# A router, eight experts and a latent attention: the first half's gates and key/value products in another order, four raw experts, and nine low halves of weights on VectorE instead of GpSimd

### What is the reference?

```python
x = x + jnp.tanh(g_xattn[0]) * _L0_xattn_ref(_layernorm(x), ctx_512, ctx_512)
x = x + jnp.tanh(g_ffn[0]) * _L0_ffn_ref(_layernorm(x), router_w, router_b, expert_w, expert_b, out_w, out_b)
x = x + jnp.tanh(g_xattn[1]) * _L1_xattn_ref(_layernorm(x), ctx_512, Wq, Wkv_expand, Wout)
x = x + jnp.tanh(g_ffn[1]) * _L1_ffn_ref(_layernorm(x), w_gate_up, w_down)

def _L0_ffn_ref(x, ...):                      # per core: x is 256 x 512
    router_probs = softmax(x @ router_w + router_b)          # 8 experts
    top_k_probs, top_k_indices = jax.lax.top_k(router_probs, 2)
    onehot = one_hot(top_k_indices, 8); gates = einsum('bsk,bske->bse', top_k_probs, onehot)
    expert_out = gelu(einsum('bsh,ehd->ebsd', x, expert_w) + expert_b)   # all 8 experts, 512 x 512 each
    combined = einsum('bse,ebsd->bsd', gates, expert_out)
    return combined @ out_w + out_b

def _L1_xattn_ref(q, latent_kv, Wq, Wkv_expand, Wout):
    qp = q @ Wq.T
    k, v = jnp.split(latent_kv @ Wkv_expand.T, 2, axis=-1)    # does not depend on x
    ...
    return out @ Wout.T
```

### What does the change do?

`RAW0` goes from 3 to 4. The gates of the first half are computed inside steps 12 and 14 and not after the last step. The products of keys and values (`k` 0, `k` 1, `v` 0, `v` 1) and the turned keys move to later and single places between the experts, and so do the VectorE and ScalarE calls that empty them. GpSimd keeps the low halves of pieces 0 to 7; pieces 10, 12, 14, 18, 22, 24, 36, 38 and 40 go to VectorE.

```diff
-RAW0 = 3
+RAW0 = 4
...
-           + [("k", 0), ("k", 1), ("expert", 0, 6), ("v", 0), ("v", 1), ("expert", 0, 7)]
-           + [("route", 1), ("expert", 1, 0), ("keys1", 0), ("mix", 0), ("expert", 1, 1), ("keys1", 1), ("expert", 1, 2),
-              ("keys1", 2), ("q", 0), ("keys1", 3)]
+           + [("k", 0), ("expert", 0, 6), ("k", 1), ("expert", 0, 7), ("v", 0)]
+           + [("route", 1), ("expert", 1, 0), ("v", 1), ("mix", 0), ("expert", 1, 1), ("keys1", 0), ("expert", 1, 2),
+              ("keys1", 1), ("q", 0), ("keys1", 2), ("keys1", 3)]
...
-    POOL_LO = {0, 1, 2, 3, 4, 5, 6, 7, 10, 12, 14, 18, 22, 24, 36, 38, 40}
+    POOL_LO = {0, 1, 2, 3, 4, 5, 6, 7}
...
-    for i, ns in ((0, (0,)), (1, (1,)), (3, (2,)), (5, (3,)), (7, (4,)), (10, (5,)), (11, (6,)), (12, (7,)), (13, (8,)),
-                  (14, (9, 10)), (15, (11, 12))):
+    for i, ns in ((0, (0,)), (1, (1,)), (3, (2,)), (5, (3,)), (7, (4,)), (10, (5,)), (11, (6, 7)), (12, (8,)), (13, (9,)),
+                  (14, (10,)), (15, (11,))):
         split_at(("step", i), *ns)
+    split_at(("expert", 0, 3), 12)
...
         # ScalarE
-            half_difference(0)
-            for e in range(RAW0):
-                raw_gelu(0, e)
-            gelu(0, 3)
+                if i == FIRST_EXPERT + 1:
+                    half_difference(0)
             o0_out(3)
...
+            splits("expert", 0, 3)
+            for e in range(RAW0):
+                raw_gelu(0, e)
             splits("expert", 0, 4)
             gelu(0, 4)
             splits("expert", 0, 5)
             gelu(0, 5)
-            for c in range(ST):
-                act.wait_ge(kst1_const, 1)
-                product_high(("k", c), ...)
+            act.wait_ge(kst1_const, 1)
+            product_high(("k", 0), ...)
+            gelu(0, 6)
             hid_out(3)
-            gelu(0, 6)
-            for c in range(ST):
-                act.wait_ge(vst1_const, 1)
-                product_high(("v", c), ...)
+            product_high(("k", 1), ...)
             splits("expert", 0, 6)
             gelu(0, 7)
+            product_high(("v", 0), ...)
             com_out(("mix", 0))
             half_difference(1)
             gelu(1, 0)
+            product_high(("v", 1), ...)
...
         # VectorE
                 if i == FIRST_EXPERT:
                     logits(0)
+                    gates_a(0)
                 splits("step", i)
-            gates_a(0)
-            gates_b(0)
+                if i == FIRST_EXPERT + 2:
+                    gates_b(0)
+            splits("expert", 0, 3)
             accumulate(0, 0)
+            accumulate(0, 1)
             splits("expert", 0, 4)
-            accumulate(0, 1)
-            accumulate(0, 2)
             add_attention0(3)
             statistics(3)
+            accumulate(0, 2)
             normalise(3)
+            accumulate(0, 3)
             splits("expert", 0, 5)
-            accumulate(0, 3)
             accumulate(0, 4)
             accumulate(0, 5)
-            for c in range(ST):
-   ...
+            keys_low(0)
             hid_low(3)
             accumulate(0, 6)
-            for c in range(ST):
-                product_low(("v", c), ...)
+            keys_low(1)
             splits("expert", 0, 6)
             accumulate(0, 7)
+            values_low(0)
             logits(1)
             gates_a(1)
             com_low(("mix", 0))
-            keys1_out(0)
             gates_b(1)
+            values_low(1)
...
         # TensorE
             expert(0, 5)
-            for c in range(ST):
-                kv("k", c)
+            kv("k", 0)
+            expert(0, 6)
+            kv("k", 1)
             turn_rows(("hid", 3))
-            expert(0, 6)
-            for c in range(ST):
-                kv("v", c)
             expert(0, 7)
+            kv("v", 0)
             route(1)
             expert(1, 0, range(3))
             turn_rows(("mix", 0))
             expert(1, 0, range(3, KC))
-            keys1(0)
+            kv("v", 1)
             mix(0)
             expert(1, 1)
-            keys1(1)
+            keys1(0)
...
```

More of the change, by code:

```diff
@@ L450, in _ @@
             deviation(3)
-            splits("expert", 0, 4)
-            splits("expert", 0, 5)
             for e in range(6, NE):
@@ L640, in _ @@
             gelu(0, 5)
-            for c in range(ST):
-                act.wait_ge(kst1_const, 1)
-                product_high(("k", c), kst1[:, c, :, 0:D1], K1_SCALE / (W_SCALE * K0_SCALE), kst1_hi)
+            act.wait_ge(kst1_const, 1)
+            product_high(("k", 0), kst1[:, 0, :, 0:D1], K1_SCALE / (W_SCALE * K0_SCALE), kst1_hi)
+            gelu(0, 6)
             hid_out(3)
-            gelu(0, 6)
-            for c in range(ST):
-                act.wait_ge(vst1_const, 1)
-                product_high(("v", c), vst1[:, c, :, 0, 0:D1], V1_SCALE / (W_SCALE * K0_SCALE), vst1_hi)
+            product_high(("k", 1), kst1[:, 1, :, 0:D1], K1_SCALE / (W_SCALE * K0_SCALE), kst1_hi)
             splits("expert", 0, 6)
             gelu(0, 7)
+            act.wait_ge(vst1_const, 1)
+            product_high(("v", 0), vst1[:, 0, :, 0, 0:D1], V1_SCALE / (W_SCALE * K0_SCALE), vst1_hi)
             com_out(("mix", 0))
@@ L653, in _ @@
             gelu(1, 0)
+            product_high(("v", 1), vst1[:, 1, :, 0, 0:D1], V1_SCALE / (W_SCALE * K0_SCALE), vst1_hi)
             splits("expert", 0, 7)
@@ L877, in gates_a, with keys_low, values_low @@
                 dve.tensor_tensor(best[:, 4:5], best[:, 0:1], best[:, 2:3], ALU.subtract).then_inc(gate_chain, 1)
+            def keys_low(c):
+                hi = kst1[:, c, :, 0:D1]
+                product_low(("k", c), kst1[:, c, :, 2 * D1:3 * D1], hi, K1_SCALE / (W_SCALE * K0_SCALE), c + 1, kst1_hi)
+                dve.tensor_copy(kst1[:, c, :, D1:2 * D1], hi).then_inc(kst1_dup, 1)
+            def values_low(c):
+                product_low(("v", c), vst1[:, c, :, 1, 0:D1], vst1[:, c, :, 0, 0:D1], V1_SCALE / (W_SCALE * K0_SCALE),
+                            c + 1, vst1_hi)
             def keys1_out(k):
@@ L1001, in _ @@
                     logits(0)
+                    gates_a(0)
                 splits("step", i)
-            gates_a(0)
-            gates_b(0)
+                if i == FIRST_EXPERT + 2:
+                    gates_b(0)
+            splits("expert", 0, 3)
             accumulate(0, 0)
+            accumulate(0, 1)
             splits("expert", 0, 4)
-            accumulate(0, 1)
-            accumulate(0, 2)
             add_attention0(3)
             statistics(3)
+            accumulate(0, 2)
             normalise(3)
+            accumulate(0, 3)
             splits("expert", 0, 5)
-            accumulate(0, 3)
             accumulate(0, 4)
             accumulate(0, 5)
-            for c in range(ST):
-                hi = kst1[:, c, :, 0:D1]
-                product_low(("k", c), kst1[:, c, :, 2 * D1:3 * D1], hi, K1_SCALE / (W_SCALE * K0_SCALE), c + 1, kst1_hi)
-                dve.tensor_copy(kst1[:, c, :, D1:2 * D1], hi).then_inc(kst1_dup, 1)
+            keys_low(0)
             hid_low(3)
             accumulate(0, 6)
-            for c in range(ST):
-                product_low(("v", c), vst1[:, c, :, 1, 0:D1], vst1[:, c, :, 0, 0:D1], V1_SCALE / (W_SCALE * K0_SCALE),
-                            c + 1, vst1_hi)
+            keys_low(1)
             splits("expert", 0, 6)
             accumulate(0, 7)
+            values_low(0)
             logits(1)
@@ L1035, in _ @@
             normalise(4)
-            keys1_out(1)
             splits("expert", 0, 7)
@@ L1039, in _ @@
             accumulate(1, 1)
+            keys1_out(0)
             hid_low(4)
-            keys1_out(2)
             splits("expert", 1, 1)
             accumulate(1, 2)
+            keys1_out(1)
             q1_low(0)
-            keys1_out(3)
+            for k in (2, 3):
+                keys1_out(k)
             splits("expert", 1, 2)
@@ L1521, in _ @@
             expert(1, 2, range(3, KC))
+            keys1(1)
+            query(0)
             keys1(2)
-            query(0)
             keys1(3)
```

### What does the profiler show before the change?

The page is one execution under the profiler, slowest core; times in us unless marked ns, Lnnn a source line. Parts: engine busy times, 40 slices in busy tenths (PEclk is TensorE's granted clock), DMA queues, the critical chain, the costliest instruction groups (busy, mean ns, idle before and its releaser), DMA issues.

```text
span 252.3 us, 4081 instructions; the slowest of 8 cores (247.3 to 252.3 us)
## 1 busy us (share of the span) xinstructions
PE 200.9 (80%) x1548; PEld 105.6 (42%) x1548; DVE 167.9 (67%) x277; ACT 122.8 (49%) x187; POOL 102.3 (41%) x80
## 2 busy tenths in 40 slices
PE   0589894999119718989798898993978899999994
PEld 0435453454004202445356444441665545444441
DVE  3679979464955892779758989678895557333211
ACT  3458774477175503463478964574566450111100
POOL 3448998982920700601763600057676400000000
PEclk9999999899856977999999999999799999999999
DMA  3592413325453070222754742265272000100001
GB/s 109 140 281 86 127 45 118 132 90 172 158 168 86 0 242 7 83 86 49 216 172 157 256 156 83 83 196 220 86 247 88 3 0 0 45 0 0 0 3 42
DMA packets 9499, 26.67 MB, mean 106 GB/s; under 512 B 2422, under 2 KB 2806, under 8 KB 9480
## 3 DMA queue, kind: packets, MB, share of 16 engines
q1 hardware_dynamic: 9048, 26.37, 33.3%
q10 hardware_dynamic: 432, 0.04, 0.1%
HBM read 25.88 MB, written 0.52 MB: 105 GB/s over the span
## 4 chain that ended last, share of the span: by engine, by line
PE 53%; DVE 27%; ACT 10%; issue 5%; DMA 3%; POOL 1%; ACTq 0%; DVEq 0%; POOLq 0%
PE pM L1341 23%; PE pO L1341 8%; PE pM L1331 7%; DVE w_big L746 5%; DVE qst L782 4%; PE pR L1220 3%; PE pT L1195 2%; ACT w_big L483 2%; PE pT L1377 2%; DVE qst L790 2%; ACT p L532 2%; PE pO L1286 2%; DVE acc L915 2%; DMA stage<-in_weights 2%; DVE first L852 1%
## 5 line engine op out<-in xcount | busy, mean ns | idle before, releaser
L1341 PE MATMUL pM<-w_big,hid 128*128 128x512 f16 x360 | 90.1, 397 | 20.0 <-ACT y L562 11.9
L1341 PEld LDWEIGHTS pM<-w_big,hid 128*128 128x128 f16 x360 | 34.6, 101 | 59.3 <-ACT y L562 12.6
L379 POOL TENSOR_TENSOR stage<-stage,wscale 128x1024 f32<-128x1024 f32 x17 | 33.6, 1975 | 40.0 <-ACT w_big L483 14.9
L746 DVE SCALAR_TENSOR_TENSOR w_big<-stage,w_big 128x1024 f16<-128x1024 f32 x19 | 31.0, 1641 | 10.3 <-ACT w_big L483 10.3
L483 ACT ACTIVATE w_big<-stage 128x1024 f16<-128x1024 f32 x32 | 33.3, 1060 | 4.7 <-DMA stage<-in_weights 4.7
L381 POOL TENSOR_TENSOR w_big<-stage,w_big 128x1024 f16<-128x1024 f32 x13 | 28.7, 2211 | 1.0
L367 POOL TENSOR_TENSOR rstd<-mean_var,minus_half 128x1 f32<-128x1 f32 x8 | 4.6, 581 | 52.9 <-DVE mean_var L733 52.9
L782 DVE TENSOR_REDUCE qst<-pR 128x2 f16<-128x512 f32 x32 | 21.5, 689 | 5.2 <-PE pR L1220 5.0
L523 ACT ACTIVATE p<-pK 128x512 f32<-128x512 f32 x32 | 18.0, 597 | 11.6 <-PE pK L1232 11.0
L391 POOL TENSOR_TENSOR p_lo<-p,p_hi 128x512 f16<-128x512 f32 x12 | 17.6, 1475 | 14.0 <-ACT p L532 14.0
L1220 PE MATMUL pR<-kT,qT 48*128 48x256 f16 x64 | 13.2, 329 | 6.8 <-DVE qT L769 4.8
(11 more groups left out here) (171 smaller groups left out, 368.0 us busy)
## 6 DMA issues: line engine op xcount, KB each, us to landing
stage<-in_weights SPq DMA_DIRECT2D x47, 512.0 KB, 4.0
x<-in_x SPq DMA_DIRECT2D x2, 256.0 KB, 4.2
out<-x SPq DMA_DIRECT2D x2, 256.0 KB, 2.7
sel<-in_sel SPq DMA_DIRECT2D x1, 320.0 KB, 7.7
ctx<-in_ctx SPq DMA_DIRECT2D x1, 128.0 KB, 2.9
ident<-in_ident SPq DMA_DIRECT2D x1, 64.0 KB, 7.5
ident<-in_ident ACTq DMA_DIRECT2D x1, 32.0 KB, 2.9
big_ident<-in_big_ident SPq DMA_DIRECT2D x1, 32.0 KB, 6.8
```

Of the source, the lines that this page charges most:

```text
L379: pool.tensor_tensor(raw, raw, wide, ALU.mult).then_inc(w_scaled, 1)
L746: dve.scalar_tensor_tensor(weight_half(n, 1), stage[:, n % W_SLOTS], W_SCALE, weight_half(n, 0), ALU.mult, ALU.subtract).then_inc(w_ok[n % ...
L1341: ins = pe.matmul(to[:, 0:w.shape[-1]], cols[:, p, k, :], w[:, q, k, :], start=(first and k == 0 and i == 0), stop=(last and k == KC - 1 a ...
```

### How long did it take before?

| | |
|---|---|
| time, median of 3 | 268.98 us (251.98 to 270.72; all: 251.98, 268.98, 270.72) |
| profiled execution | 254.28 us, span of its slowest core 252.3 us, of the eight cores 247.3 to 252.3 us |
| TensorE busy | 200.9 us (80%) |
| VectorE busy | 167.9 us (67%), 277 instructions |
| ScalarE busy | 122.8 us (49%) |
| GpSimd busy | 102.3 us (41%), 80 instructions |
| chain that ended last | TensorE 53%, VectorE 27%, ScalarE 10% |

### What was predicted before the run?

TensorE was taken to wait for VectorE and ScalarE, with GpSimd holding up the gate chain. 7 + 5 + 3 - 2 = 13 us saved from 252.0 us gives 239 us, range 232 to 256 us.

### Did it help?

The edit saved 3.1% of the run time.

The changed kernel takes 245.08 us (median of 4 runs, 244.85 to 245.94). Four executions of the kernel before are on record: 251.98, 252.80, 268.98 and 270.72 us; the two long ones are of a second, slower state, in which a die shows a lower granted clock, and such executions are left out of every comparison. The ratio to the kernel before is 0.9686, 95% interval 0.9651 to 0.9722: about 8 us less. The profiled execution took 244.95 us, the span of its slowest core is 242.9 us (238.1 to 242.9 over the cores).

The account below looks back on a forecast made before the run.

Parts of the forecast that it names:

- The main cause: GpSimd holds VectorE up: 128x8 gate operations take 1.90 and 1.97 us, not 0.17; two low halves 4.27 us, one alone 1.23.
- First term: After the last attention step, TensorE's idle time ahead of expert 4 falls from 10.94 to about 4 us, 7 us saved.
- Second term: Between key products and expert 6, a 6.53 us wait and slow start shrink, low-half pair takes 2.5 us; 5 us saved.
- Third term: Later on the chain, stage buffers come free sooner and a 3.10 us low half takes 1.23 us; 3 us saved.
- The charge of 1 us for VectorE's added work in full stages: Nine more pieces, about 11 us on VectorE, mostly in its idle time; 1 us lost in stages where it is full.
- The charge of 1 us for gate operations between the steps: Gate operations moved to stand between the first half's attention steps cost 1 us.
- the strongest way to a loss: Early gates and added low halves make VectorE late in steps 12 to 15 and second attention: about 253 us; 3% slower.

### Why was the prediction wrong in size?

The prediction was 239 us, 13 us under 252.0 us, with 88% on faster. The direction was right, the size was not. The kernel took 245.1 us, 0.969 of the time before, about 8 us less. What failed first of all is a term of the sum: 1 us was charged for the gate operations that stand between the attention steps now, and they cost 5.0 us. A second term, 5 us saved between expert 5 and the second half, came out at 2.5 us. And the starting point was left open: the sum was counted from 252.0 us, but the time before was stated as a median of 268.98 us, against which 239 us promises 11% less, where no row carried more than 13 us. The executions of the kernel before that the runs are compared with took 252.0 to 254.4 us, so 252.0 us was the right start; the range of 232 to 256 us held both readings and so said little of the change.

**The main cause, GpSimd's operations that hold up VectorE's, was right.** Before the change an operation of VectorE on 128x8 elements took 1.9 us beside a GpSimd operation and 0.17 us alone. With the nine low halves moved to VectorE and nothing else, the kernel took 0.960 (0.950 to 0.970) of its time before, as much as the whole change, and VectorE's busy time fell from 167.9 to 161.4 us although it had nine operations more. With the same nine pairs of GpSimd operations left in as work for nobody, it took 1.051 (1.047 to 1.055) of the time before, and VectorE was busy for 185.4 us. The Trainium skill (SBUF — State Buffer, "Who interferes with whom") states that a VectorE instruction with two inputs in SBUF contends with a GpSimd instruction that reads SBUF, and calls the lock on the port pair that they share an exclusive one. The trace agrees: gate operations with two operands that began beside a GpSimd operation ended 0.02 us after it, on every core. The same section says that tensor_reduce never contends on trn2, and the ones within the gate chain took 0.15 to 0.16 us throughout.

**First term, 7 us saved behind the last attention step: 8.1 us.** The prediction said that the idle time of 10.94 us ahead of expert 4 falls to about 4 us. Expert 4 starts without a wait now, expert 5 waits 4.85 us in its place, while ScalarE loads a table, applies gelu to the four raw experts and makes two high halves. From expert 3 to expert 5 it is 12.4 us, where it was 20.5 us. The new order with the early gates and the fourth raw expert gives all of it even with the nine pairs still on GpSimd; the moved low halves alone give 3.7 us.

**Second term, 5 us saved up to the second half: 2.5 us.** The wait of 6.53 us ahead of expert 6 went as foreseen. From expert 5 to expert 3 of the second half, the stretch that holds all the moved products, it is 42.8 us before and 40.3 us after. What the prediction did not see is the order on VectorE: the new place of the first value product puts its emptying behind the low halves of two pieces (2.35 us), and the first expert of the second half waits for it, 2.37 us, and then takes 4.02 us for nine matmuls, with a mean granted clock of 0.60 between 92 and 100 us. With the emptying put ahead of the two low halves and nothing else changed, the kernel took 241.4 us, and the stretch 37.4 us: then the term is 5.4 us.

**Third term, 3 us in the second half's attention: 3.0 us.** The low half that took 3.10 us took 1.14 us, and the load on the chain 3.20 us in place of 3.79 us. With the low halves moved alone the stretch was 2.7 us shorter, with the new order alone 1.7 us, and cores of one execution differ by up to 3 us in it, so that the match is in part luck.

**The charge of 1 us for VectorE's added work in full stages: nothing of it is seen.** With the low halves moved alone no stretch is longer than before; the one from the output product to the second query product took 56.0 us in both. The 1.1 us by which this one is longer in the changed kernel are a product of turned keys that stands behind the output product now and stood ahead of it before. That a loss of this size appears is luck. The one place where added work of VectorE is seen to cost is the second term: piece 18, one of the two whose low halves stand ahead of the first value product, is one of the nine.

**The charge of 1 us for gate operations between the steps: 5.0 us. This is the term that failed.** The prediction took GpSimd to be quiet, but the change leaves it pieces 6 and 7, and puts the early gates exactly beside them. Four gate operations took 1.33, 1.79, 1.82 and 1.97 us, the row maxima behind them came late, TensorE waited 2.49 us and its granted clock was 0.72 in the 6 us after. With those two pieces on VectorE as well, the four took 0.17 us and less, the stretch from expert 1 to expert 3 fell from 12.8 to 7.8 us and the kernel to 239.8 us. That this is close to the 239 us of the prediction is chance, for the second term was still short in that kernel. With the gates back behind the steps instead it took 244.7 us, for then ScalarE waits for them, 3.0 us more between expert 3 and expert 5. What the two repairs, pieces 6 and 7 on VectorE and the values emptied first, give together was not run.

The terms as measured, 8.1 and 2.5 and 3.0 us won and 5.0 us lost, come to some 8.5 us. The prediction named the early gates as the strongest way to a loss, by making VectorE late in steps 12 to 15, together with the added low halves, and priced this at the whole gain. It was right in steps 12 to 15, and in the second attention nothing of it is seen. The price of the early gates could be read before the change, by asking which GpSimd operations run in steps 12 and 13 (two pieces, about 8 us with a gap of 1.07 us between them in the trace of before) and taking 1.9 us for each gate operation that starts beside one.

### What carries over to other kernels?

Before an engine is given work to relieve another, look at the durations of small operations on the relieved one. Where operations of one form take either 0.17 us or the rest of a neighbour's instruction, as here, the help can cost more than it brings, and taking it back can save time although the busy engine gets more to do. A chain of small dependent operations is bad company for long GpSimd operations, since one link after another can wait for the rest of one; put it where GpSimd is quiet, not only where its engine is idle. When two parts of a change take from the same wait, their gains don't add: 4.0% and 2.6% apart were 3.1% together. And when stretches between two marks are compared, see that the same products stand between the marks: one moved product looked like a loss of 1.1 us.

### What did the runs show that was not expected?

- The work for nobody did not merely bring the old time back. 42.4 us of GpSimd operations added 24.0 us to VectorE's busy time and about 23 us to the kernel, and the kernel was 5% slower than the one before, where GpSimd's operations were of use. VectorE makes nine low halves more in it than in the kernel before, and they were held up too.
- The hold-up goes both ways: in the trace of the kernel before, a low half of VectorE runs from 63.21 to 64.44 us in its usual 1.23 us, and GpSimd's subtraction of 128x1024 elements that starts beside it at 63.40 us takes 3.01 us, where most others take 2.12 to 2.20 us.
- A wait of TensorE of about 2.4 us cost more than itself. Beside the 2.49 us wait in the steps stand 1.7 us for expert 2 at the lower granted clock (4.45 us against 2.75 us). Of the kernel after, core 3, busy time, granted clock and DMA of three stretches:

```profile
52.00:58.00 6.00, 3.51 (x32) 1.56 (x30) 5.93 (x7) 3.05 (x6) 3.56 (x2) 1.00 0.45 132
58.00:64.00 6.00, 5.48 (x34) 2.10 (x31) 2.59 (x6) 1.46 (x3) 0.53 (x1) 0.72 0.62 220
64.00:70.00 6.00, 6.00 (x68) 3.05 (x61) 3.32 (x11) 4.70 (x9) 0.00 (x0) 1.00 0.26 87
```

The third number from the end is the granted clock. It is 1.00, the level of 2.4 GHz, in the first stretch, where TensorE is busy for 3.51 of 6 us; its mean is 0.72 in the second, as it spends a part of it at 1.2 GHz, and 1.00 again in the third.
